# Written-out orders for the start and the end of a fused attention and feed-forward kernel, and another way to fold the first expert and a mean into W_i

**Profile.** One profiled execution on the slowest core, in us unless ns is written; L12 is line 12 of the kernel. 1 busy time (PEld: TensorE's weight loads), 2 busy tenths in 40 slices (PEclk: granted clock), 3 DMA queues, 4 the chain that ended last, 5 costly groups with the idle time before them and its releaser, 6 DMA issues.

```text
span 1023.6 us, 27917 instructions
## 1 busy us (share of the span) xinstructions
PE 967.6 (95%) x10466; PEld 894.3 (87%) x10466; DVE 721.7 (71%) x1442; ACT 550.5 (54%) x1002; POOL 571.8 (56%) x591
## 2 busy tenths in 40 slices
PE   3779999999999999999999999999999999999976
PEld 2369999999999999999999999999999999999876
DVE  2588777777777777777777777777777777776632
ACT  2155555565555556555555655555565555555533
POOL 4555555566555556655555665555566555556522
PEclk9799999999999999999999999999999999999999
DMA  7411110111111011111101111111111111100000
GB/s 197 153 37 38 43 59 28 57 58 49 56 41 56 27 54 56 48 54 42 56 31 51 56 52 50 43 54 33 49 56 56 46 48 51 37 28 22 19 14 11
DMA packets 54672, 51.65 MB, mean 50 GB/s; under 512 B 4962, under 2 KB 54242, under 8 KB 54626
## 3 DMA queue, kind: packets, MB, share of 16 engines
q1 hardware_dynamic: 53762, 51.01, 16.2%
q10 hardware_dynamic: 864, 0.00, 0.0%
HBM read 42.56 MB, written 8.44 MB: 50 GB/s over the span
## 4 chain that ended last, share of the span: by engine, by line
PE 85%; DVE 6%; ACT 5%; issue 2%; POOL 0%; ACTq 0%; DVEq 0%
PE i L1177 18%; PE y L1201 17%; PE s L1105 9%; PE o L1118 6%; PE y L1026 5%; PE i L1026 4%; PE i L1016 4%; PE y L1016 4%; PE i L1189 3%; PE y L1035 3%; PE y L1153 3%; PE s L1089 2%; DVE O_lo L754 2%; DVE Q_lo L754 2%; ACT O_hi L561 2%; ACT Q_hi L538 2%
## 5 line engine op out<-in xcount | busy, mean ns | idle before, releaser
L439 POOL TENSOR_TENSOR T<-T,top 128x512 f32<-128x512 f32 x256 | 265.7, 1053 | 319.0 <-DVE top L738 318.7
L446 POOL TENSOR_TENSOR H_lo<-hf,H_hi 128x512 fp32r<-128x512 f32 x128 | 162.8, 1295 | 107.2 <-ACT H_hi L601 107.2
L547 ACT ACTIVATE PT<-s 128x512 f32<-128x512 f32 x256 | 146.7, 599 | 128.3 <-PE o L1118 73.8
L729 DVE SCALAR_TENSOR_TENSOR T<-s,rstd,bias 128x512 f32<-128x512 f32 x256 | 184.9, 744 | 2.5 <-issue 1.7
L738 DVE TENSOR_REDUCE top<-T 128x4 f32<-128x512 f32 x256 | 166.5, 672 | 0.9
L1177 PE MATMUL i<-XT_lo,wi_hi 128*128 128x256 f32 x512 | 147.2, 288 | 1.2 <-DVE hf L809 1.2
L1201 PE MATMUL y<-wf_hi,H_lo 128*128 128x256 f32 x512 | 145.8, 285 | 2.5 <-POOL H_lo L446 2.5
L809 DVE SCALAR_TENSOR_TENSOR hf<-r,val,i 128x512 f32<-128x512 f32 x128 | 95.4, 746 | 74.6 <-ACT i L592 74.2
L1177 PE MATMUL i<-XT_hi,wi_lo 128*128 128x256 f32 x512 | 143.7, 281 | 0.0
L1177 PE MATMUL i<-XT_hi,wi_hi 128*128 128x256 f32 x512 | 143.6, 280 | 0.0
L1201 PE MATMUL y<-wf_lo,H_hi 128*128 128x256 f32 x512 | 143.1, 280 | 0.0
(11 more groups left out here) (142 smaller groups left out, 2219.0 us busy)
## 6 DMA issues: line engine op xcount, KB each, us to landing
CT<-ctx_t SPq DMA_DIRECT2D x32, 256.0 KB, 2.8
XL<-x_t SPq DMA_DIRECT2D x32, 256.0 KB, 2.7
XS<-x SPq DMA_DIRECT2D x32, 256.0 KB, 3.0
X<-x SPq DMA_DIRECT2D x32, 256.0 KB, 3.5
out<-X SPq DMA_DIRECT2D x32, 256.0 KB, 2.2
MB<-mask_scratch SPq DMA_DIRECT2D x32, 128.0 KB, 3.0
bias<-bias_scratch SPq DMA_DIRECT2D x4, 256.0 KB, 5.1
wi_raw<-wi_t SPq DMA_DIRECT2D x1, 1024.0 KB, 7.9
```

Source lines behind the costliest of these rows:

```text
L439: nc.gpsimd.tensor_tensor(T[:, b, j, :, :], T[:, b, j, :, :], top[:, b, j, :].unsqueeze(2).broadcast_to([P, 4, SEQ]), ALU.subtract).then_i ...
L446: nc.gpsimd.tensor_tensor(HS[1][:, 2 * n:2 * n + 2, :], hf[:, n % 2, :].rearrange("p (f t) -> p f t", f=2), HS[0][:, 2 * n:2 * n + 2, :].b ...
L547: act.activation(PT[:, j, :], s_bank[j][:, :], ACT.Exp).then_inc(exp_done, 1)
L729: nc.vector.scalar_tensor_tensor(out=T[:, b, j, :, :].rearrange("p i k -> p (i k)"), in0=s_bank[j][:, :], scalar=rstd1[:, par, b:b + 1], i ...
```

**Old kernel.**

- time, median of 3 runs: 1024.1 us (1022.66 to 1025.54)
- the profiled execution, its own time: 1025.34 us
- its span in the profile: 1023.6 us
- TensorE busy: 967.6 us (95%)
- VectorE busy: 721.7 us (71%)
- ScalarE busy: 550.5 us (54%)
- GpSimd busy: 571.8 us (56%)
- HBM read and written: 42.56 and 8.44 MB

**Reference program.**

```python
x = x + tanh(g_xattn) * attn(src=ctx, dst=layernorm(x), mask, Wq, Wk, Wv, Wo, rel_bias)
# scores = q k^T + bias[head, bucket(k - q)]; masked keys get -1e9; softmax; (attn v) Wo^T
h = layernorm(x)
for k in (0, 1):                                   # the two experts named by top_k_indices
    inter = relu(h @ wi.T + (h @ A[k].T) @ B[k].T)   # A: 16 x 256, B: 1024 x 16
    out += top_k_values[k] * (inter @ wo.T)
x = x + tanh(g_ffn) * out
```

**Modification.** Steps -2 to 3 and 30 to 33 no longer use the common order: each engine gets a `prologue` and an `epilogue` in which every call is written out, in an order of its own. The steps between stay as they are. Loads are issued in another order, the tables for bias and mask and group 1's inputs before W_i and the experts' weights. The mean of W_i is computed as one row that is added under the first expert's rows (`lb_row`), so one matmul gives both parts. The experts' signed copy moves from GpSimd to ScalarE. The last group's chain uses the score banks and `i_bank[0]` instead of `y_bank` and the two hidden banks.

```diff
+PRO = 4
 LOOP_FROM = 6
+EPI = NG - 2
...
+        def chain_bank(g):
+            return s_bank[0] if is_last(g) else y_bank
+
+        def hidden_bank(g, n):
+            return (s_bank[1], s_bank[2], s_bank[3], i_bank[0])[n] if is_last(g) else i_bank[n % 2]
...
 @block.sync
...
-            (eleven loads of the experts' rows, after a wait on setup_idx)
+            sp.dma_start(w_raw["v"], wv_t.rearrange("(c p) d -> p c d", p=P)).then_inc(setup_v, 16)
+            sp.dma_start(XS[:, 0, :, :], x_v[0]).then_inc(x_loaded[0], 16)
+            sp.wait_ge(mask_conv, 1)
+            sp.dma_start(mask_scratch, mask_big[:, :].bitcast(F32)).then_inc(mask_stored, 16)
             sp.wait_ge(bias_row_ready, 1)
             sp.dma_start(bias_scratch, bias_row[:, :]).then_inc(bias_stored, 16)
+            sp.dma_start(XS[:, 1, :, :], x_v[1]).then_inc(x_loaded[1], 16)
+            sp.dma_start(CT[:, 1, :, :], ctx_v[1]).then_inc(ctx_loaded[1], 16)
...
             sp.wait_ge(mask_stored, 16)
             load_mask(0, 0)
+            sp.dma_start(XL[:, 1, :, :], xt_v[1]).then_inc(xt_loaded[1], 16)
             sp.dma_start(wi_raw[:, :, :], wi_t.rearrange("(c p) f -> p c f", p=P)).then_inc(setup_wi, 16)
-            sp.dma_start(XS[:, 1, :, :], x_v[1]).then_inc(x_loaded[1], 16)
...
+            (twelve loads of the experts' rows, after a wait on setup_idx)
...
 @block.vector
+            def first_expert_mean_rows(f):
+                half_f = slice(512 * f, 512 * f + 512)
+                dve.wait_ge(w0_mean, f + 1)
+                dve.wait_ge(setup_la, 64)
+                nc.vector.tensor_tensor(lb_row[:, half_f], lb_row[:, half_f], o_bank[0:2 * RANK, :], ALU.add
+                                        ).then_inc(w0_row, 1)
...
 @block.tensor
-            def first_expert(bank_, c, f):
-                half_f = slice(512 * f, 512 * f + 512)
-                nc.tensor.matmul(bank_[:, :], mean_neg[:, :], wi_raw[:, 0, half_f], start=True, stop=False)
-                nc.tensor.matmul(bank_[:, :], mean_neg[:, :], wi_raw[:, 1, half_f], start=False, stop=False)
-                nc.tensor.matmul(bank_[:, :], la_row[:, c * P:(c + 1) * P], ls_raw[0:RANK, half_f],
-                                 start=False, stop=True).then_inc(w0_psum, 1)
...
+            def first_expert_means(f):
...
+                for c in range(DC):
+                    last = nc.tensor.matmul(o_bank[0:2 * RANK, :], mean_sel[:, :], wi_raw[:, c, half_f],
+                                            start=(c == 0), stop=(c == DC - 1))
+                last.then_inc(w0_mean, 1)
+
+            def first_expert(f):
...
+                for c, bank_ in ((0, o_bank), (1, y_bank)):
+                    nc.tensor.matmul(bank_[:, :], la_row[:, c * P:(c + 1) * P], lb_row[:, half_f],
+                                     start=True, stop=True).then_inc(w0_psum, 1)
...
+            def prologue():
+                bias_table()
+                query_weight_means()
+                keys(whole[0])
+                queries(whole[0])
+                values(whole[0])
+                scores(whole[0], 0)
+                first_expert_means(0)
+                transpose_scores(whole[0], 0, 0)
+                lora_means()
+                scores(whole[0], 1)
+                first_expert_means(1)
+                keys(whole[1])
+                first_expert(0)
...
+            def epilogue():
...
+                attention_output(whole[30])
+                transpose_scores(whole[31], 1, 3)
+                hidden_input(whole[30])
+                attend(whole[31], 1)
+                inner(whole[30])
+                hidden_first(whole[30], 0)
+                attended_by_token(whole[31], 1)
+                hidden_second(whole[30], 0)
+                hidden_first(whole[30], 1)
+                attention_transposed(whole[31])
+                hidden_first(whole[30], 2)
+                hidden_second(whole[30], 1)
+                attention_output(whole[31])
+                hidden_second(whole[30], 2)
+                hidden_first(whole[30], 3)
+                hidden_input(whole[31])
+                hidden_output(whole[30], 0)
...
+            prologue()
+            for early in range(PRO, LOOP_FROM):
                 step(0, early)
             with pe.Fori(0, LOOPS) as i:
                 step(i, LOOP_FROM)
                 step(i, LOOP_FROM + 1)
-            for late in range(LOOP_FROM + 2 * LOOPS, NG + 2):
+            for late in range(LOOP_FROM + 2 * LOOPS, EPI):
                 step(0, late)
+            epilogue()
```

More of the change, by code:

```diff
@@ L491, in step @@
                     lower(near[1], 0, 3)
-            for early in range(-2, LOOP_FROM):
+            def prologue():
+                context_low(whole[0])
+                query_input_low(whole[0])
+                first_deviation(whole[0])
+                context_low(whole[1])
+                lower(whole[0], 0, 0)
+                lower(whole[0], 0, 1)
+                lower(whole[0], 0, 2)
+                lower(whole[0], 0, 3)
+                lower(whole[0], 1, 0)
+                query_input_low(whole[1])
+                pool.wait_ge(xq_lo, 2)
+                expert_step_low(0)
+                pool.wait_ge(step_split, 3)
+                lower(whole[0], 1, 1)
+                first_deviation(whole[1])
+                lower(whole[0], 1, 2)
+                lower(whole[0], 1, 3)
+                lower(whole[1], 0, 0)
+                context_low(whole[2])
+                query_input_low(whole[2])
+                pool.wait_ge(xq_lo, 3)
+                expert_step_low(1)
+                pool.wait_ge(step_split, 4)
+                lower(whole[1], 0, 1)
+                first_deviation(whole[2])
+                lower(whole[1], 0, 2)
+                lower(whole[1], 0, 3)
+                lower(whole[1], 1, 0)
+                lower(whole[1], 1, 1)
+                lower(whole[1], 1, 2)
+                lower(whole[1], 1, 3)
+                query_input_low(whole[3])
+                context_low(whole[3])
+                first_deviation(whole[3])
+                hidden_low(whole[0], 0)
+                second_deviation(whole[0])
+                lower(whole[2], 0, 0)
+                lower(whole[2], 0, 1)
+                hidden_low(whole[0], 1)
+                hidden_low(whole[0], 2)
+                hidden_low(whole[0], 3)
+                lower(whole[2], 0, 2)
+                lower(whole[2], 0, 3)
+                lower(whole[2], 1, 0)
+                lower(whole[2], 1, 1)
+                lower(whole[2], 1, 2)
+                lower(whole[2], 1, 3)
+                lower(whole[3], 0, 0)
+                first_deviation(whole[4])
+                lower(whole[3], 0, 1)
+                context_low(whole[4])
+                query_input_low(whole[4])
+                hidden_low(whole[1], 0)
+                hidden_low(whole[1], 1)
+                lower(whole[3], 0, 2)
+                second_deviation(whole[1])
+                hidden_low(whole[1], 2)
+                lower(whole[3], 0, 3)
+                hidden_low(whole[1], 3)
+                lower(whole[3], 1, 0)
+                lower(whole[3], 1, 1)
+                lower(whole[3], 1, 2)
+                lower(whole[3], 1, 3)
+                lower(whole[4], 0, 0)
+                lower(whole[4], 0, 1)
+                context_low(whole[5])
+                lower(whole[4], 0, 2)
+                lower(whole[4], 0, 3)
@@ new lines, in epilogue @@
+            def epilogue():
+                hidden_low(whole[28], 0)
+                hidden_low(whole[28], 1)
+                lower(whole[30], 1, 0)
+                lower(whole[30], 1, 1)
+                second_deviation(whole[28])
+                hidden_low(whole[28], 2)
+                hidden_low(whole[28], 3)
+                first_deviation(whole[31])
+                query_input_low(whole[31])
+                lower(whole[30], 1, 2)
+                lower(whole[30], 1, 3)
+                lower(whole[31], 0, 0)
+                lower(whole[31], 0, 1)
+                lower(whole[31], 0, 2)
+                hidden_low(whole[29], 0)
+                hidden_low(whole[29], 1)
+                hidden_low(whole[29], 2)
+                lower(whole[31], 0, 3)
+                hidden_low(whole[29], 3)
+                second_deviation(whole[29])
+                lower(whole[31], 1, 0)
+                lower(whole[31], 1, 1)
+                lower(whole[31], 1, 2)
+                lower(whole[31], 1, 3)
+                hidden_low(whole[30], 0)
+                second_deviation(whole[30])
+                hidden_low(whole[30], 1)
+                hidden_low(whole[30], 2)
+                hidden_low(whole[30], 3)
+                hidden_low(whole[31], 0)
+                hidden_low(whole[31], 1)
+                hidden_low(whole[31], 2)
+                hidden_low(whole[31], 3)
+                second_deviation(whole[31])
@@ L670, in step @@
                     exps(near[0], 0, 1)
[L671 to L685, removed]
```

(143 more changed lines are left out.)

771 lines of the change are left out of this document (642 added, 129 removed).

**Predicted.** TensorE was taken to set the time, with gains only in its 44 us idle at both ends and the setup's matmuls. 1024.1 - 12 (start) - 8 (end) = 1004 us, between 994 and 1015.

**After the run.** Run time went down by 2.8%.

The changed kernel takes 994.96 us (median of 4 runs, 993.63 to 997.67) against 1023.38 us (1022.18 to 1025.54) for the kernel before. The ratio is 0.9723, with a 95% interval of 0.9696 to 0.975: 28.4 us faster.

A forecast was written before the change was run, and what follows sets the result against it.

The forecast's parts named there:

- TensorE sets the time and the loop is left alone: Loop: TensorE is busy 197.2 of 200 us and the change leaves that part alone.
- The hold-up by group 1's statistics is worth much of the start: Start: VectorE waits 7.24 us for group 1's statistics, whose load stands behind W_i, holding up group 0's ready keys.
- With that load and the bias table ahead of W_i: Start: issuing group 1's statistics load and the bias table before W_i brings the first scores some 8 us earlier.
- Folding the expert takes 4 us less of TensorE: Start: matmuls folding the expert into W_i fall from twelve to eight of about 1 us, taking 4 us off TensorE.
- Part of the earlier start comes back as waits for VectorE: Start: VectorE, busy 64.5 of 100 us with the same weight splits to do, gives back part of the earlier start.
- the start's sum: First 100 us, where TensorE idles 28.2 us: 12 us counted as the gain, since not all of it adds up.
- the 8 us forecast for the first scores: Start: the first scores expected some 8 us earlier with group 1's statistics load and the bias table ahead of W_i.
- The end gives 8 of 16.1 us idle: Last 64 us: TensorE idles 16.1 us, of which 8 us are counted; a last chain and final store stay exposed.
- Interleaving fills those waits: End: group 30's feed-forward fills group 31's chain waits of 1.4 us or so per low part, keeping the clock up.

**Why the prediction was right in direction and too small.**

The kernel got faster by 28.4 us, from 1023.4 to 995.0 us; 20 us were forecast, 12 of them at the start and 8 at the end, and 995.0 us lies only 1 us inside the lower end of the stated range, 994 to 1015. **The main cause is that two bare stretches, one before the loop and one behind it, were shortened by about 14 us each, and the loop carried the first through to the end.** With the new start alone the kernel took 1010.4 us against 1024.4, 14.0 us less. The other 14.4 us came with the new end; by the medians themselves, 1010.4 and 995.0 from two sessions, it is 15.5 us.

**TensorE sets the time and the loop is left alone.** Right. The loop has TensorE busy 197.1 of 200 us after and 197.2 before; group 28 ends 15.2 us earlier where group 0 ended 16.6 us earlier.

**The hold-up by group 1's statistics is worth much of the start.** Right in mechanism. VectorE works its calls off in their order, so a wait of 7.24 us for a load that only group 1 needed held group 0's finished keys. Moving that one load ahead, with all else as before, took 6.6 us off the time by the ratio, with an interval of 4.1 to 9.1 us. The Trainium skill says the same of the engine ("TensorE: Matmul & The Clock Gate", section "Architectural detail: the array is 16× 32×32, not 1× 128×128"): ScalarE and VectorE take their instructions strictly first in, first out. By that rule, the trace agrees: the keys' low part began at 27.51 us, right behind the late statistics.

**"With that load and the bias table ahead of W_i" as the cure.** The cure was misnamed. The bias table's load stood ahead of W_i in the kernel before, too; what is new is that it stands ahead of the experts' rows. And putting the changed kernel's loads back in their old order left the ratio at 0.9726 against 0.9723, since the new order of calls on VectorE had taken the same wait away. Either cure takes the wait away; that the second adds something on top isn't shown (2.4 us by the medians, nothing by the ratios). The first scores of the changed kernel did come 10.1 us earlier (19.44 against 29.58 us), but the first addition of the bias only 5.5 us, because VectorE now waited 7.8 us for the experts' rows ahead of it.

**Folding the expert takes 4 us less of TensorE.** Right, at one and the same clock. By the rows it took 13.4 us before and 11.0 after, but a part of the old matmuls (43.2 to 50.8 us, mean granted clock 0.78) and the new means (0.50) ran at the low level. At the full clock the old folding took 11.6 us, and the new one would take about 7.6, an estimate from four pieces of 1.9 us. With the old folding put back into the new start, the kernel took 1001.2 us, 6.3 us more by the medians and 4.1 by the ratios. The trace shows two causes and no run separates them: less work, and its place. The first mean is computed while TensorE has nothing else to do (it stood idle for 9.25 us there without it), and what VectorE waits for shrank from six matmuls (5.8 us) to two (1.9 us). Of the start's 14.0 us the held-up keys are worth 6.6 and the folding 4 to 6, each measured by itself; that they add up isn't shown, nor what the rest is.

**Part of the earlier start comes back as waits for VectorE.** Wrong. From the first addition of the bias to group 0's end it took 73.6 us before and 62.5 us after; the gain grew on the way. VectorE was busy 64.5 of the first 100 us before and 75.4 after, so it had room that the waits had hidden. With 12 us forecast and 14.0 measured in time (15.2 us by group 28 in the traces), the start's sum came close, in part by luck: the first addition moved less than the 8 us forecast for the first scores, and nothing of it was lost behind.

**The end gives 8 of 16.1 us idle.** This is the term that was mis-sized: it measured 14.4 us, or 15.5 by the medians. From group 27's end to the end of the span, 114.2 us before and 98.5 after, TensorE ran the same 984 matmuls. Its idle time there fell from 16.5 to 5.6 us, which is 10.9 us. Its busy time fell from 97.7 to 92.9 us, another 4.8 us that the forecast gave no term, though it said that interleaving keeps the clock up. These are the windows of the kernel before and of the changed one:

```profile
909.40:1023.60 114.20, 97.72 (x984) 90.80 (x984) 58.52 (x114) 53.01 (x96) 44.62 (x46) 0.97 0.06 20
...
895.10:993.60 98.50, 92.89 (x984) 87.85 (x977) 59.14 (x114) 53.27 (x96) 44.60 (x46) 0.99 0.07 23
```

In the idle end before, the granted clock had dropped, and from 990 to 1010 us it was 0.83 on average. A matmul of the attention output there started 0.21 us after the one before, against 0.12 us at the full clock (timeline of TensorE of the kernel before):

```profile
996.93 0.41 PE L1026 MATMUL y<-wo_hi,O_hi 128*128 128x256 f32 x1
997.14 0.41 PE L1026 MATMUL y<-wo_hi,O_lo 128*128 128x256 f32 x1
```

These are the two levels, 1.2 and 2.4 GHz. For 256 columns the Trainium skill ("TensorE: Matmul & The Clock Gate", section "Wait — 56ns, not 53.3ns?") gives N ÷ 1.2 GHz, or 213 ns, at the low level, and N ÷ 2.4 GHz plus about 2.5 ns, or 109 ns, at the high one. The first agrees with the rows; at the second the rows show a little more.

Some 26 matmuls ran at the wider spacing, which makes about 2.5 of the 4.8 us, an estimate. The rest need not be the clock: the profile counts a matmul of 256 columns as busy for 0.28 us where the next starts after 0.12, so each stop of the stream adds 0.16 us of busy time. The timelines show 18 such stops before and 6 after, which would make 1.9 us.

**Interleaving fills those waits.** Half the mechanism. The prediction didn't speak of the banks. With the new order but the old banks the kernel took 1005.3 us, with the new banks but the old order 1005.8, with neither 1010.4, with both 995.0 (997.4 with both and the loads in their old order, in the same session as the other three). The order has work to put between the links of group 31's chain; the shared bank forbids it, since group 31's inner product must wait until group 30's result has been read out. How much of this is that bank and how much the two hidden banks, no run separates. Only with a bank of its own can group 31's feed-forward part run inside group 30's. The last two groups then end 4.3 us apart instead of 18.5 (order alone), 21.9 (banks alone) and 26.8 (before).

**What to carry to other kernels.**

A software pipeline written as one common step pays at both ends; count for each end the idle time and also the matmuls that run at the lower clock in it. Where an engine waits for a load, ask first whether that call needs to stand there: moving the call or moving the load each took the wait away here. To overlap the last two items, give the last one buffers of its own, taken from stages that have already finished, and reorder: here either alone gave about a third of what both gave (4.6 and 5.2 us against 14.4 to 15.5).

**What the runs showed of the hardware that was not expected.**

The same prologue, instruction for instruction, brought group 0 to its end at 87.9, 88.8, 89.0 and 92.3 us in four profiled executions (of the changed kernel and of three kernels that differ from it only in the end). The mean granted clock from 25 to 50 us was 0.85, 0.76, 0.87 and 0.72 in them. One execution thus differs from another by up to 4.4 us in a start full of loads, and the 2.4 us between the two orders of loads can't be told from that.

The mean granted clock of the end follows the idle time only loosely: 1.00 over the last 34 us of the run with the banks alone (TensorE busy 23.9 us), and 0.88 in that with the order alone (busy 24.4 us). The busy shares are nearly the same. All four executions of each agree with this: over the whole execution the clock was 0.991 to 0.995 with the banks alone and 0.986 to 0.990 with the order alone. What decides it stays open. One and the same kernel isn't steady in it either: in fourteen executions of the kernel before it lay between 0.983 and 0.993, and the times between 1022.1 us (at 0.992) and 1029.2 us (at 0.985).
